# Inverting softmax row sums: a VectorE reciprocal from PSUM in place of ScalarE's Ln and Exp

## The diff under test

ScalarE's two instructions per unit, `Ln` from PSUM into `zi` and `Exp` with scale -1 over `zi`, are gone. In their place `divide` on VectorE begins with one `reciprocal` of the 128x512 float32 sums in PSUM into `zi`, and then does the same multiplication as before. The `RB` bank that held the sums is now released by VectorE, through the semaphore `v_zi`, so that TensorE waits for ScalarE's count and VectorE's count before it writes the bank again; `ZBEF` holds the second count.

```diff
 USE = {}
+ZBEF = {}
 _n = [0, 0]
+_z = [0, 0]
 for _i in range(NSTEP):
     _c = chunk_of(_i)
     if ("c", _c) not in USE:
         USE["c", _c] = _n[_c % 2]
+        ZBEF["c", _c] = _z[_c % 2]
         _n[_c % 2] += 1
     for _u in range(32):
         if LAST[_u] + LAG == _i:
             USE["z", _u] = _n[(_c + 1) % 2]
-            _n[(_c + 1) % 2] += 1
+            ZBEF["z", _u] = _z[(_c + 1) % 2]
+            _z[(_c + 1) % 2] = _u + 1
...
         def denominators(u, i):
             b = (chunk_of(i) + 1) % 2
             if USE["z", u]:
                 t.wait_ge(a_r[b], USE["z", u])
+            if ZBEF["z", u]:
+                t.wait_ge(v_zi, ZBEF["z", u])
             t.wait_ge(v_sum, SUMS[u + 1])
...
         def project(c, m0, m1):
             b = c % 2
             if m0 == 0 and USE["c", c]:
                 t.wait_ge(a_r[b], USE["c", c])
+            if m0 == 0 and ZBEF["c", c]:
+                t.wait_ge(v_zi, ZBEF["c", c])
...
         def divide(u):
             kv, s = UNITS[u]
-            v.wait_ge(a_zi, u + 1)
+            b = (chunk_of(LAST[u] + LAG) + 1) % 2
+            v.wait_ge(p_z, u + 1)
+            if u:
+                v.wait_ge(v_y, u)
+            else:
+                v.wait_ge(a_tab, 1)
+            v.reciprocal(zi.ap(), RB[b]).then_inc(v_zi, 1)
+            v.wait_ge(v_zi, u + 1)
             v.wait_ge(p_y, u + 1)
             v.tensor_tensor(qyh.ap()[:, s * 2048 + kv * 512:s * 2048 + (kv + 1) * 512],
                             YB[u % 2], zi.ap(), ALU.mult).then_inc(v_y, 1)
...
-        def inverse(u, i):
-            b = (chunk_of(i) + 1) % 2
-            a.wait_ge(p_z, u + 1)
-            if u >= 1:
-                a.wait_ge(v_y, u)
-            else:
-                a.wait_ge(a_tab, 1)
-            a.activation(zi.ap(), RB[b], AF.Ln, scale=1.0).then_inc(a_r[b], 1)
-            a.wait_ge(a_r[b], USE["z", u] + 1)
-            a.activation(zi.ap(), zi.ap(), AF.Exp, scale=-1.0).then_inc(a_zi, 1)
...
             if i < NA:
                 weights(i)
-            if i - LAG in LAST:
-                inverse(LAST.index(i - LAG), i)
```

More of the change, by code:

```diff
@@ L324, in build_nc @@
     v_x2, v_h2t, v_a, v_of, v_st, v_fin = S("v_x2"), S("v_h2t"), S("v_a"), S("v_of"), S("v_st"), S("v_fin")
-    a_tab, a_ln, a_rs, a_k1, a_e, a_zi = S("a_tab"), S("a_ln"), S("a_rs"), S("a_k1"), S("a_e"), S("a_zi")
+    a_tab, a_ln, a_rs, a_k1, a_e, v_zi = S("a_tab"), S("a_ln"), S("a_rs"), S("a_k1"), S("a_e"), S("v_zi")
     a_r = [S("a_r0"), S("a_r1")]
```

## The computation

```python
# x: (4, 2048, 2048) float32, 16 heads of 128, 4 key/value heads
q, k, v = heads(ln(x) @ Wq.T), heads(ln(x) @ Wk.T), heads(ln(x) @ Wv.T)
att = jnp.einsum('bkgqd,bkjd->bkgqj', q, k) / sqrt(128)
att = jnp.where(mask, att, -inf)          # causal, window of 1024, 4 sink keys
att = jax.nn.softmax(att, axis=-1)        # exp(att) / sum of exp(att) over the keys
y = jnp.einsum('bkgqj,bkjd->bkgqd', att, v)
x = x + ln(y @ Wo.T)
h = ln(x)
x = x + ln((silu(h @ Wgate.T) * (h @ Wup.T)) @ Wdown.T)
```

## Baseline

| quantity | before |
|---|---|
| median of 3 runs | 1699.23 us |
| profiled execution, its own time | 1694.27 us |
| its span on the slowest core | 1692.7 us |
| spans of the 8 cores | 1687.6 to 1692.7 us |
| TensorE (PE) busy | 1647.3 us, 97% |
| VectorE (DVE) busy | 1004.8 us, 59% |
| ScalarE (ACT) busy | 571.9 us, 34% |
| granted TensorE clock, 8 cores | 0.993 to 0.999 |

### One profiled run, no edit

How to read it: one execution, slowest core, us unless ns; L and a number is a source line. 1 busy time by engine, 2 the same in 40 slices (tenths; PEclk the granted TensorE clock), 3 DMA queues, 4 the chain that set the end, 5 groups by cost and what they waited for, 6 DMA issues and landing times.

```text
span 1692.7 us, 24310 instructions; the slowest of 8 cores (1687.6 to 1692.7 us)
## 1 busy us (share of the span) xinstructions
PE 1647.3 (97%) x7896; PEld 756.4 (45%) x7896; DVE 1004.8 (59%) x1464; ACT 571.9 (34%) x926; POOL 123.9 (7%) x238
## 2 busy tenths in 40 slices
PE   4999999999999999999999999999999999999997
PEld 1544444444444444444444444444444444444443
DVE  4911255546764676577567657656856775655357
ACT  1632577866642222222222222122222212222014
POOL 0000110000010001100110100010001000000000
PEclk9999999999999999999999999999999999999999
DMA  8840764123486444554543554355264527454964
GB/s 220 252 80 1 115 102 74 27 59 100 115 201 123 85 75 76 106 93 75 100 79 71 101 99 85 66 101 99 54 118 79 99 51 125 75 100 76 220 166 162
DMA packets 42601, 173.74 MB, mean 103 GB/s; under 512 B 4848, under 2 KB 4976, under 8 KB 37488
## 3 DMA queue, kind: packets, MB, share of 16 engines
q0 software_dynamic: 33408, 121.65, 41.3%
q1 hardware_dynamic: 9072, 50.53, 8.9%
HBM read 277.02 MB, written 16.78 MB: 174 GB/s over the span
## 4 chain that ended last, share of the span: by engine, by line
PE 87%; DVE 5%; DMA 3%; issue 2%; ACT 2%; DVEq 0%; POOL 0%; ACTq 0%; POOLq 0%; SPq 0%
PE ps L656 41%; PE ps L664 17%; PE ps L592 5%; PE ps L581 5%; PE ps L788 3%; PE ps L490 3%; PE ps L481 3%; PE ps L626 2%; PE ps L558 2%; PE ps L529 2%; PE ps L496 2%; DMA wpair<-wd_pe 1%; DMA xt<-x_tiles 1%; DVE out_tm L1208 1%; DVE bn L839 1%
## 5 line engine op out<-in xcount | busy, mean ns | idle before, releaser
L656 PE MATMUL ps<-h,wpair 128*128 128x512 f16 x976 | 220.6, 379 | 0.0
L656 PE MATMUL ps<-f,wpair 128*128 128x512 f16 x976 | 220.6, 379 | 0.0
L656 PE MATMUL ps<-h,wrow 128*128 128x512 f16 x976 | 220.6, 379 | 0.0
L988 DVE TENSOR_TENSOR wrow<-wpair 128x2048 bf16<-128x2048 bf16 x61 | 74.6, 1223 | 127.0 <-PE ps L656 127.0
L1062 DVE TENSOR_TENSOR ps<-tgb,ps 128x512 f32<-128x512 f32 x109 | 75.6, 693 | 120.7 <-PE ps L656 77.8
L656 PEld LDWEIGHTS ps<-h,wpair 128*128 128x128 bf16 x976 | 95.5, 98 | 115.2
L656 PEld LDWEIGHTS ps<-f,wpair 128*128 128x128 bf16 x976 | 95.5, 98 | 115.2
L656 PEld LDWEIGHTS ps<-h,wrow 128*128 128x128 bf16 x976 | 95.0, 98 | 114.7 <-issue 0.3
L1359 ACT COPY ps<-ps 128x512 f32<-128x512 f32 x109 | 62.2, 571 | 243.4 <-PE ps L664 177.1
L450 POOL DMA_DIRECT2D wpair<-wgu_pe x128 | 68.4, 544 | 828.3 <-PE ps L656 356.5
L592 PE MATMUL ps<-wob,qyh 128*128 128x512 bf16 x512 | 119.1, 379 | 1.0 <-DVE qyh L924 1.0
(11 more groups left out here) (134 smaller groups left out, 2032.6 us busy)
## 6 DMA issues: line engine op xcount, KB each, us to landing
wpair<-wgu_pe POOLq DMA_DIRECT2D x128, 512.0 KB, 7.6
wpair<-wd_pe POOLq DMA_DIRECT2D x64, 512.0 KB, 7.0
xt<-x_tiles SPq DMA_DIRECT2D x15, 1024.0 KB, 8.0
wqr<-wq_pe POOLq DMA_DIRECT2D x16, 512.0 KB, 5.7
wob<-wo_t POOLq DMA_DIRECT2D x16, 512.0 KB, 16.6
xo<-x_tiles SPq DMA_DIRECT2D x8, 1024.0 KB, 8.1
x2s<-row SPq DMA_DIRECT2D x8, 1024.0 KB, 10.7
x2r<-x2s SPq DMA_DIRECT2D x8, 1024.0 KB, 28.3
```

What stands on the lines that cost most here:

```text
L656: mm = t.matmul(bk, weights[:, c * 128:(c + 1) * 128], moving(c), start=(first and c == 0), stop=(c == 7), skip_group_check=True)
L988: v.tensor_tensor(wrow.ap(), p.ap()[:, 1024:3072], _ap(p, 0, [[4096, 128], [3072, 2], [1, 1024]]), ALU.add).then_inc(v_p52, 1)
```

## On the chip

New time over old: 1.065, so slower.

The changed kernel takes 1806.78 us (median of 4 runs) where the one before takes 1697.34 us (median of 4 runs, the three runs told of before the prediction and one more); the ratio is 1.065, with a 95% interval of 1.063 to 1.067. In each set one run was slow, at a lower granted clock (2126.64 and 2036.31 us), and every ratio and interval in this document leaves such runs out. The forecast was 1735 us, with a range that ended at 1765 us.

A forecast was written before the change was run, and what follows sets the result against it. The prediction took TensorE as the bound before the change and VectorE after it: 1699 us, minus 2 gained, plus 23 of missing VectorE room and 14 for its fixed order, gave 1734, stated as 1735 us, range 1694 to 1765 us.

The forecast's parts named there:

- TensorE bounds the stage: Over the 32 units TensorE is busy 284.6 of 288 us, so less ScalarE work gains 2 us at most.
- The reciprocal takes about 4.1 us: VectorE's new instruction per unit, estimated at 4.1 us because no row timed a reciprocal.
- The factor of six multiplications: Assumed that float32 division on VectorE takes about six passes per element, each like the 0.69 us multiplication over 512 columns.
- the forecast's own sum: Whole kernel: 1699 - 2 + 23 + 14 = 1734 us, given as 1735 us.
- missing room: VectorE lacks 4.1 - 3.15 = 0.95 us per unit, 23 us over 24 units; the last eight units fit.
- VectorE's room of 3.15 us per unit: VectorE's idle time in three 52 us stretches, 75.6 us for 24 units; the reciprocal exceeds it, making VectorE the bound.
- 0.6 us per unit, 14 us in all: Added for idle time VectorE can't use, with the reciprocal ahead of next units' mask and sums that TensorE awaits.
- The chance for slower by 2%, 0.52: Whole kernel slower by over 2%: chance 0.52, against 0.47 for within 2% and 0.01 for faster by over 2%.
- The range's top of 1765 us: Whole kernel's upper limit, from a reciprocal of eight passes, 5.5 us, partly hidden.

## Afterwards

### Why the prediction was wrong

The change cost 6.5% because VectorE, late in its fixed order and with an operation of 3.35 us, now releases a PSUM bank that TensorE needs almost at once. All 77.9 us that TensorE newly waits for VectorE's inversion are waits for this bank. Both halves count, the late release and the length. Where ScalarE copied the sums out first and VectorE took the same reciprocals from SBUF, the kernel took 1737.4 us in place of 1806.8: releasing the bank early takes away 69 of the 110 us. With a one-pass operation of 0.69 us and the late release kept, the kernel took 1732.2 us: the short operation takes away 75. With both taken away it took 1695.4 us, no different from the kernel before. So the late release alone costs 38 us, the long operation alone 43 us, and the two together 110.

- *TensorE bounds the stage, and taking Ln and Exp off ScalarE gives at most 2 us.* Right: where ScalarE only copied the sums out, without the Exp, and VectorE did a one-pass operation, the ratio was 0.9995 (0.998 to 1.001), a gain of at most 0.2%.
- *The reciprocal takes about 4.1 us.* The factor of six multiplications stood on no row; no run shows it, and the reciprocal takes 3.35 us, 4.9 of them. With this number the forecast's own sum would have been lower still: 24 x (3.35 - 3.15) = 5 us of missing room, and 1699 - 2 + 5 + 14 = 1716 us, so this isn't where it failed.
- *VectorE's room of 3.15 us per unit decides, and it becomes the bound.* This is the step that failed. It compared totals of busy and idle time. VectorE wasn't full: in the 412 us that hold the attention units of the changed kernel it idled for 133 us. With the same VectorE instructions in another order, the inversion ahead of the step's mask, the kernel took 23 us less (1783.9 us), which a bound by VectorE's work doesn't allow. TensorE lost its time in 23 waits of 0.6 to 8.3 us, 77.9 us in all, for single instructions that came late. Only where the bank was freed early did VectorE come near its limit, busy for 82 to 88% of each of three stretches of 52 us from 192 to 348 us.
- *What the forecast left out:* the bank. The diff shows it, as new waits on `v_zi` before a chunk and before the matmul of sums, and the program's order shows the rest: two banks alternate between chunks and sums, so that the bank is wanted in the very next step for 14 of the 32 units (13 times by a chunk, once by the next sums; among them all seven from step 97 on). Before, ScalarE had freed it 0.75 us after the sums were there. After, in one wait of 5.54 us at the same place, VectorE came to it 2.8 us after the sums were there and held it 3.35 us more.
- *0.6 us per unit, 14 us in all, for VectorE's fixed order.* Right in kind, too small: with the bank freed early and two buffers for the sums, where this and the missing room are what is left, the kernel was 34 us over the one before; the two are not separated.
- *What the forecast didn't price:* TensorE's clock. After long waits TensorE runs at the lower level for a while: after one of 5.44 us the granted clock was 0.50, and eight matmuls took 3.57 us that take 1.89 us at 1.00. The same matmuls cost 29 us more of busy time, on top of 75 us of added idle time. A loss in waits came out 1.4 times as large as the waits.
- *The chance for slower by 2%, 0.52, leant the right way,* but by luck: it rested on the reciprocal's price, taken too high, and with the measured one the forecast's way of counting gives 1716 us, 1% slower. The range's top of 1765 us rested on VectorE's work alone and so was too low.

### What to carry to other kernels

When an operation moves to another engine, look first at which buffers or banks it now releases, how soon the next user wants them, and what stands ahead of it in the new engine's order; spare time in total says little about any of these. Evict PSUM with the shortest operation on the engine that comes to it first, and do the slow part from SBUF; here that took back 69 of the 110 us, and leaving the inversion on ScalarE, whose Ln frees the bank in 0.60 us, was still better. A long instruction on an engine with in-order work delays what stands behind it, by up to its full length, even on an engine that is a third idle.

### What the hardware showed

VectorE's reciprocal of 128x512 costs the same from PSUM to SBUF in float32 (3354 ns in the mean), from SBUF to SBUF in float32 (median 3352 ns) and in bf16 (median 3346 ns): neither source nor type helps.
TensorE's two clock levels can be read in one group of instructions, eight matmuls of the output projection in the changed kernel, three times within some 20 us:

```profile
430.92 1.89 PE L600 MATMUL ps<-wob,qyh 128*128 128x512 bf16 x8
...
438.68 3.57 PE L600 MATMUL ps<-wob,qyh 128*128 128x512 bf16 x8 [5.44 <-DVE zi L936]
...
447.98 1.89 PE L600 MATMUL ps<-wob,qyh 128*128 128x512 bf16 x8
```

The first eight ran at 2.4 GHz (granted clock 1.00 from 426 to 433 us), with TensorE busy until then. The second eight, after 5.44 us of waiting, ran at 1.2 GHz (0.50 from 438.6 to 443 us) and took 1.7 us longer. TensorE worked on without a long wait, and the third eight ran at 2.4 GHz again (1.00 from 446 to 450 us). The Trainium skill, page "TensorE: Matmul & The Clock Gate", section "What's actually happening", says that an idle TensorE drops to 1.2 GHz and comes back to 2.4 GHz only after sustained work. These rows agree.
